# Attention over a graph on one core: the order of masks and copies, and the place of the output projection

**Profile.** One profiled execution on the slowest core, in us unless ns is written; L12 is line 12 of the kernel. 1 busy time (PEld: TensorE's weight loads), 2 busy tenths in 40 slices (PEclk: granted clock), 3 DMA queues, 4 the chain that ended last, 5 costly groups with the idle time before them and its releaser, 6 DMA issues.

```text
span 2243.8 us, 37962 instructions
## 1 busy us (share of the span) xinstructions
PE 1953.9 (87%) x9575; PEld 950.7 (42%) x9582; DVE 1656.1 (74%) x2686; ACT 1400.5 (62%) x2118; POOL 1378.1 (61%) x817
## 2 busy tenths in 40 slices
PE   4977676299999999999999999999999999999995
PEld 3543222144444444444444444444444444444442
DVE  2548996777776776777677677767767776776776
ACT  3214444376776676677667667766766776676773
POOL 0026997266766675666667566666756666665663
PEclk9979998599999999999999999999999999999997
DMA  7100000054454353445434344544435454444543
GB/s 188 38 0 0 0 0 1 9 103 84 86 102 76 75 96 74 92 82 102 77 75 93 74 94 80 102 77 77 91 74 98 77 102 79 80 89 77 98 80 70
DMA packets 635424, 166.90 MB, mean 74 GB/s; under 512 B 631920, under 2 KB 633200, under 8 KB 635376
## 3 DMA queue, kind: packets, MB, share of 16 engines
q1 hardware_dynamic: 628672, 160.90, 38.2%
q10 hardware_dynamic: 6704, 5.40, 0.8%
HBM read 13.13 MB, written 2.10 MB: 7 GB/s over the span
## 4 chain that ended last, share of the span: by engine, by line
PE 65%; issue 13%; DVE 8%; POOL 6%; SPq 4%; DMA 2%; ACT 1%; DVEq 1%; POOLq 0%; ACTq 0%
PE ps L819 17%; PE ps L849 11%; PE ps L845 10%; PE ps L830 8%; PE ps L863 5%; PE ps L879 3%; POOL adjT L1548 2%; PE ps L632 2%; DVE masked L1360 2%; DVE y_lo L1389 2%; PE ps L856 2%; POOL tmp_d L1544 2%; PE ps L870 2%; SPq L272 2%; SPq L269 1%
## 5 line engine op out<-in xcount | busy, mean ns | idle before, releaser
L1360 DVE CUSTOM_DVE_ANT_0 masked<-ps,adj_mask,cur_scale 128x1024 f32<-128x1024 f32 x576 | 736.6, 1279 | 41.4 <-PE ps L819 26.3
L1593 POOL TENSOR_TENSOR d_lo<-probs,d_hi 128x1024 f16<-128x1024 f32 x288 | 614.5, 2137 | 189.2 <-ACT d_hi L456 171.9
L1585 POOL TENSOR_SCALAR zm<-zc 128x512 f32<-128x512 f32 x144 | 276.4, 1919 | 431.9 <-issue 307.1
L1372 DVE COPY pt<-ps 128x1024 f32<-128x1024 f32 x288 | 352.5, 1224 | 255.6 <-PE ps L830 254.8
L447 ACT ACTIVATE probs<-masked,neg_max 128x1024 f32<-128x1024 f32 x288 | 329.9, 1145 | 282.4 <-DVE neg_max L1360 282.2
L447 ACT ACTIVATE probs<-masked,shift 128x1024 f32<-128x1024 f32 x288 | 328.2, 1140 | 145.1 <-PE ps L830 80.1
L819 PE MATMUL ps<-ax,y_hi 128*128 (+1 forms) x1152 | 345.6, 382 | 30.4 <-DVE neg_max L1360 28.9
L819 PE MATMUL ps<-ax,y_lo 128*128 (+1 forms) x1152 | 344.9, 381 | 0.0
L830 PE MATMUL ps<-ident,probs 128*128 128x128 f32 x2304 | 302.3, 274 | 38.9 <-DVE pt L1372 36.8
L456 ACT ACTIVATE d_hi<-probs 128x1024 f16<-128x1024 f32 x288 | 304.4, 1057 | 30.9 <-ACT probs L447 10.6
L830 PEld LDWEIGHTS ps<-ident,probs 128*128 128x128 f32 x2304 | 264.5, 141 | 114.6 <-DVE pt L1372 63.0
(11 more groups left out here) (252 smaller groups left out, 2306.3 us busy)
## 6 DMA issues: line engine op xcount, KB each, us to landing
pt_hi<-d_hi SPq DMA_TRANSPOSE x288, 3.2
pt_lo<-d_lo SPq DMA_TRANSPOSE x288, 3.3
adjT<-in_adjT ACTq DMA_DIRECT2D x8, 512.0 KB, 11.7
tmp_d<-in_adj SPq DMA_DIRECT2D x8, 512.0 KB, 3.4
x_nat<-in_x SPq DMA_DIRECT2D x8, 256.0 KB, 7.3
out<-x SPq DMA_DIRECT2D x4, 512.0 KB, 4.5
w_all<-in_WhT ACTq DMA_DIRECT2D x2, 256.0 KB, 6.1
w_out<-in_W_out ACTq DMA_DIRECT2D x2, 256.0 KB, 7.1
```

Source lines behind the costliest of these rows:

```text
L1360: nc.vector.tensor_tensor_reduce(out=masked[:, t % 2, :], in0=ps[:, 2 * (t % 2):2 * (t % 2) + 2, :].rearrange("p a b -> p (a b)"), in1=adj ...
L1372: nc.vector.tensor_copy(pt[:, :, t % 4 * P:t % 4 * P + P], ps[:, 4:6, :].rearrange("p a (m n) -> p (a m) n", n=P)).then_inc(s("copied"), 1)
L1585: g.tensor_scalar(zm[:, cc, :], zc[:, cc, :], 0.0, -0.99, ALU.min, ALU.mult).then_inc(s("zm"), 1)
L1593: g.tensor_tensor(d_lo[:, t, :], probs[:, t, :], d_hi[:, t, :], ALU.subtract).then_inc(s("d_lo"), 1)
```

**Starting point.**

| what | value |
|---|---|
| time, median of 3 runs (lowest to highest) | 2247.04 us (2246.75 to 2251.23) |
| the profiled execution: own time, span | 2245.62 us, 2243.8 us |
| TensorE matmuls (PE) busy | 1953.9 us, 87% |
| VectorE (DVE) busy | 1656.1 us, 74% |
| ScalarE (ACT) busy | 1400.5 us, 62% |
| GpSimd (POOL) busy | 1378.1 us, 61% |
| masks, L1360, x576 | 736.6 us busy, 1279 ns each |
| copies of turned tiles, L1372, x288 | 352.5 us busy, 1224 ns each |

**Computes.**

```python
def gat_layer(x, graph, W, b):
    h = x @ W
    s = jnp.einsum('bnd,bmd->bnm', h, h) * graph
    s = jnp.where(s == 0.0, NEG_INF, s)
    a = jax.nn.softmax(s, axis=2)
    return jnp.einsum('bnm,bmd->bnd', a, h) + b
heads = jax.vmap(lambda W, b: gat_layer(flow_x, graph, W, b))(Wh, bh)   # B, N = 8, 1024; 8 heads, 64 in, 128 out
cat = jnp.moveaxis(heads, 0, 2).reshape(B, N, H * D)
x = jax.nn.leaky_relu(cat, negative_slope=0.01)
out = gat_layer(x, graph, W_out, b_out)                                 # 1024 in, 64 out
```

**Change tried.** VectorE's masks go one tile further ahead: in step t it makes mask t + 2 (in steps 6 and 7 the first two of the next unit) before it copies turned tile t. The output projection moves from bank 7 in steps 4 and 5 to bank 4 in steps 0 to 3, two heads a step, and the special order of the unit behind it (`late`) falls away; TensorE waits for the projection's low parts before it turns tile 4. The third weighted-sum part of step 2 goes to step 1. The copies of turned tiles are all on VectorE before and after.

```diff
 # ScalarE
-    act.activation(high, ps[cc * F:cc * F + F, 7, :], ACT.Copy, scale=h_inv[cc * F:cc * F + F, :]).then_inc(s("h_hi"), 1)
+    act.activation(high, ps[cc * F:cc * F + F, 4, :], ACT.Copy, scale=h_inv[cc * F:cc * F + F, :]).then_inc(s("h_hi"), 1)
...
-                    if t == 0 and late:
-                        take_proj(v - 2, 1, out_unit)
-                    if t == (1 if late else 0) and not first:
+                    if t == 0 and not first:
                         take_y(v, 1)
-                    if t == 0 and not first:
                         take_sum(v - 1, 0)
...
                     if t == 4:
+                        if h_batch is not None:
+                            take_h(h_batch, 0)
+                            take_h(h_batch, 1)
...
-                    if t == 6 and h_batch is not None:
-                        take_h(h_batch, 0)
-                        take_h(h_batch, 1)
-                    if t == 7 and not first and h_batch is None:
+                    if t == 7 and not first:
                         take_proj(v - 1, 1, prev_out)
...
 # TensorE, make_h
                 if part == 0:
-                    pe.wait_ge(s("cat"), 2 * HEADS * q + 2 * HEADS + 2)
-                for h in range(HEADS // 2 * part, HEADS // 2 * part + HEADS // 2):
+                    pe.wait_ge(s("copied"), 4 * HEADS * q + 4 * HEADS + 4)
+                if part in (0, 3):
+                    pe.wait_ge(s("cat"), 2 * HEADS * q + 2 * HEADS + (2 if part == 3 else 0))
+                for h in (2 * part, 2 * part + 1):
                     for cc in range(2):
-                        last = nc.tensor.matmul(ps[cc * F:cc * F + F, 7, :], w_out[:, h, 0:F], cat[:, h, cc * HALF:cc * HALF + HALF],
+                        last = nc.tensor.matmul(ps[cc * F:cc * F + F, 4, :], w_out[:, h, 0:F], cat[:, h, cc * HALF:cc * HALF + HALF],
...
-                if part == 1:
+                if part == 3:
                     last.then_inc(s("h_made"), 2)
...
 # TensorE, unit
+                    if t < 4 and h_batch is not None:
+                        make_h(h_batch, t)
                     if t >= 6:
                         weigh(v, 0, t - 6, o)
                     elif t < 4 and not first:
-                        for cc, part in (((0, 2), (0, 3)), ((1, 0),), ((1, 1),), ((1, 2), (1, 3)))[t]:
+                        for cc, part in (((0, 2), (0, 3)), ((1, 0), (1, 1)), (), ((1, 2), (1, 3)))[t]:
                             weigh(v - 1, cc, part, prev_out)
                     if t >= BY_DMA:
+                        if t == BY_DMA and h_batch is not None:
+                            pe.wait_ge(s("h_lo"), 2 * h_batch + 2)
                         turn(v, t)
-                    if t == 0 and late:
-                        pe.wait_ge(s("z"), 2 * (v - 1))
-                        make_y(v, 1, o)
...
-                    if t == 4 and h_batch is not None:
-                        pe.wait_ge(s("y_out"), 2 * v + 3)
-                        make_h(h_batch, 0)
-                    if t == 5 and h_batch is not None:
-                        make_h(h_batch, 1)
-                    if t == (5 if h_batch is None else 6) and not first:
-                        if h_batch is not None:
-                            pe.wait_ge(s("h_lo"), 2 * h_batch + 2)
-                        elif last:
+                    if t == 5 and not first:
+                        if last:
                             pe.wait_ge(s("z"), 2 * v - 1)
...
-                    if t == (6 if h_batch is None else 7) and not first:
+                    if t == 6 and not first:
                         project(v - 1, 1, prev_out)
-                    if t == 7 and not last and h_batch is None:
+                    if t == 7 and not last:
...
 # VectorE, unit
-                    if t < 7:
-                        mask(v, t + 1)
+                    if t < 6:
+                        mask(v, t + 2)
                     elif not last:
-                        if not out_unit:
+                        if t == 6 and not out_unit:
...
-                        mask(v + 1, 0)
-                    if t == 6 and h_batch is not None:
+                        mask(v + 1, t - 6)
+                    if t == 4 and h_batch is not None:
                         take_h(h_batch, 0)
                         take_h(h_batch, 1)
-                    if t == 1 and late:
-                        take_y(v, 1)
...
-                    if t == (5 if h_batch is None else 6) and not first:
+                    if t == 5 and not first:
                         normalise(v - 1, 1)
...
             mask(0, 0)
+            mask(0, 1)
```

More of the change, by code:

```diff
@@ L494, in take_back, with unit @@
                 act.activation(x2[:, b], ps[:, 7, :].bitcast(FP16), ACT.Copy).then_inc(s("h_x2"), 1)
-            def unit(v, first=False, last=False, out_unit=False, h_batch=None, late=False, prev_out=None, next_out=None, back=()):
+            def unit(v, first=False, last=False, out_unit=False, h_batch=None, prev_out=None, next_out=None, back=()):
                 prev_out = out_unit if prev_out is None else prev_out
@@ L554, in _ @@
                 unit(q * HEADS + 1, h_batch=q - 1)
-                unit(q * HEADS + 2, late=True)
+                unit(q * HEADS + 2)
                 with act.Fori(3, HEADS + 1) as j:
@@ L558, in _ @@
             unit((B - 1) * HEADS + 1, h_batch=B - 2)
-            unit((B - 1) * HEADS + 2, late=True)
+            unit((B - 1) * HEADS + 2)
             with act.Fori((B - 1) * HEADS + 3, B * HEADS - 1) as v:
@@ L566, in _ @@
             unit(v0 + 1, out_unit=True, h_batch=B - 1, back=((0, 4),))
-            unit(v0 + 2, out_unit=True, late=True, back=((4, 5),))
+            unit(v0 + 2, out_unit=True, back=((4, 5),))
             unit(v0 + 3, out_unit=True, back=((0, 6), (4, 7)))
@@ L1395, in take_h, with unit @@
                 high, low = [ax[w, q, half] if isinstance(q, int) else ax[w, bass.ds(q, 1), half].squeeze(1) for w in (slice(0, F), slice(F, P))]
-                nc.vector.scalar_tensor_tensor(low, ps[cc * F:cc * F + F, 7, :], h_inv[0:F, :], high, ALU.mult, ALU.subtract).then_inc(s("h_lo"), 1)
-            def unit(v, first=False, last=False, out_unit=False, h_batch=None, late=False, prev_out=None, next_out=None, back=()):
+                nc.vector.scalar_tensor_tensor(low, ps[cc * F:cc * F + F, 4, :], h_inv[0:F, :], high, ALU.mult, ALU.subtract).then_inc(s("h_lo"), 1)
+            def unit(v, first=False, last=False, out_unit=False, h_batch=None, prev_out=None, next_out=None, back=()):
                 for t in range(T):
-                    if t < 7:
-                        mask(v, t + 1)
+                    if t < 6:
+                        mask(v, t + 2)
                     elif not last:
-                        if not out_unit:
+                        if t == 6 and not out_unit:
                             dve.wait_ge(s("masked"), 8 * v + 9)
@@ L1407, in unit @@
                             dve.wait_ge(s("cur_scale"), v + 2)
-                        mask(v + 1, 0)
-                    if t == 6 and h_batch is not None:
+                        mask(v + 1, t - 6)
+                    if t == 4 and h_batch is not None:
                         take_h(h_batch, 0)
                         take_h(h_batch, 1)
-                    if t == 1 and late:
-                        take_y(v, 1)
-                    early = {0: any(t_back == 0 for t_back, b in back), 4: h_batch is not None or any(t_back == 4 for t_back, b in back)}
+                    early = {0: any(t_back == 0 for t_back, b in back), 4: any(t_back == 4 for t_back, b in back)}
                     if t == 0 and early[0]:
@@ L1423, in unit @@
                         normalise(v - 1, 0)
-                    if t == (5 if h_batch is None else 6) and not first:
+                    if t == 5 and not first:
                         normalise(v - 1, 1)
                     if t == 0 and not first:
-                        if not late and not early[0]:
+                        if not early[0]:
                             take_y(v, 1)
```

**Predicted.** The prediction took TensorE to be busy nearly all the time, with its largest waits in a unit's second half; 26 us gained in steady units less 12 us at eight projections nets 14 us: 2233 us, 2207 to 2253 us in 8 of 10.

**Outcome.** The kernel needs nearly the same time, 0.39% more.

The kernel after takes 2258.0 us (median of 6 runs, 2254.15 to 2259.68), the kernel before 2247.86 us in the same rounds (6 runs, 2246.75 to 2252.14). The ratio is 1.0039, with a 95% interval of 1.0026 to 1.0052: slower by 0.4%, where 0.6% faster was forecast. The span of the profiled execution went from 2243.8 to 2252.3 us, at the same busy shares (TensorE 87%, VectorE 74%).

A forecast was written before the change was run, and what follows sets the result against it.

The forecast's parts named there:

- the price of the projection: Output projection, once in eight units: the change gives back about 1.5 us a batch, 12 us over eight projections.
- the stall: Before the turn of tile 4, TensorE waits for mask 6 and both low parts: some 2.6 us against 0.9 us.
- its own matmuls: Of the 8.1 us a batch for the projection, its two groups of 3.65 us, 7.2 us, stay.
- 0.4 us in a steady unit: Second half of a steady unit: mask 6 moves into VectorE's idle time, 0.4 us in some 64 units, 26 us.
- The gain at mask 6: Next unit's first scores: TensorE reaches them at about 1019.9 instead of 1020.34; taken as 0.4 us a unit.
- A rival in the prediction: Copies behind masks hold back turns of tiles 5 and 7 by 0.3 us each: 2271 us; chance of slower 0.18.
- the first half of a unit: There ScalarE's row of exponentials and high parts sets the step; it should stay as it is.
- the wait for the copy of tile 4: Before the turn of tile 5, TensorE's wait of 0.61 us grows by 0.2 us, as the copy starts later.
- the wait for mask 6: Before the next unit's first scores, TensorE's wait of 0.50 us goes.

**Why the prediction was wrong.**

The prediction was a gain of 0.6%, 2233 us, from 0.4 us in each of some 64 steady units (26 us) less 1.5 us in each of eight output projections (12 us). It came out 0.4% slower, 2258 us. The directions of both terms were right, and both sizes were off, each by some 11 to 13 us against the forecast.

- **The main cause of the loss** is the order of VectorE's work in the one unit of eight that also makes the output projection. The low parts (what VectorE still has to make of the projection's result, once ScalarE has made the high parts) stand behind mask 6, mask 6 cannot start before TensorE has made the scores of tile 6 in the same step, and TensorE may not go on to turn tile 4 without the low parts. TensorE idled 3.26 us there, and ran the next 3.3 us at a granted clock of 0.55. With the low parts moved ahead of mask 6, and nothing else changed, the kernel took 2226.5 us instead of 2258.0 us: the whole loss against the kernel before (10 us) and 21 us more.
- **The step that failed: the price of the projection.** The prediction saw the stall in advance, put it at some 2.6 us against 0.9 us of stall before, and took a loss of 1.5 us a batch. (Its own terms, 1.2 and 1.53 us, give 2.7 us, and less 0.9 us a loss of 1.8 us.) Measured, the projection's cost over steady units rose from 8.1 to 11.0 us, by 2.9 us: 23 us instead of 12 us over eight. The term that was mis-sized is the stall. With the low parts ahead of mask 6 the projection costs 7.0 us, about the 7.2 us that the forecast had for its own matmuls; so the low parts' place costs 4.0 us a batch, not 2.6 us. These are 3.26 us of idle time and 1.64 us of slow turn and scores behind it, less a wait of 0.93 us for the copy of tile 4 that the stall hides. The slow stretch the forecast had put at nothing; that it is the lower clock's, and follows from the idle time, was shown with 14 unused matmuls in the wait: the clock stayed at 1.00 and the kernel took 2250.4 us. And the stall was booked as a price of the change, where it was a price of one line's place.
- **The other step that failed: 0.4 us in a steady unit.** Units came 23.36 us apart instead of 23.57 us, 0.2 us less, so 13 us instead of 26 us. The gain at mask 6 came nearly as worked out, 0.35 us instead of 0.4 us: from the scores of tile 6 to the next unit's first scores 5.06 us instead of 5.41 us. The rest went in the next steps, where the copy of tile 6 now stands behind the next unit's mask 0 and holds back the turn of tile 7 by some 0.15 us. With that copy put ahead of the mask, units came 23.21 us apart, so this size is shown. A rival in the prediction named this mechanism, with 0.3 us each at the turns of tiles 5 and 7 on top of the forecast; at tile 7 it was half of that, and what tile 5 lost is within the 5.06 us.
- **Right:** the first half of a unit stayed as it was (9.07 us from the scores of tile 3 to those of tile 6 before, 9.08 us after; ScalarE shows no idle time in most of it, 1030.1 to 1038.4 in the trace after); the wait for the copy of tile 4 grew (0.61 to 0.93 us, by 0.3 us where 0.2 us was forecast) while the wait for mask 6 (0.50 us) went.
- **Not considered at all: the parts act on each other.** The masks two ahead alone, with the projection in its old place, took 2261.1 us: they gain 0.2 us a unit and lose more at the projection, where the low parts and the low part of y stand behind masks as well. The projection's new place alone, with masks one ahead and the weighted sum in its old step, took 2236.1 us, a gain of 0.6%. The moved weighted sum costs 0.8 us a unit when masks are one ahead (2279.3 us with the new place of the projection), and nothing when they are two ahead (2227.8 and 2226.5 us). The change thus put a part that gains together with one that takes that gain away.

What stays open: the kernel with the copies of tiles 6 and 7 ahead of the next unit's masks (2230.6 us) and the one that turns tile 4 before the scores of tile 6 (2244.3 us) settle at 23.4 us a unit. Why was read from their waits alone and not tested further.

**What to carry to other kernels.**

When an engine is made to work further ahead, look at every short operation that stands behind the longer-sighted one in its fixed order: the early operation may wait for something that is only made in the same step, and all behind it waits too. Put what another engine is waiting for ahead of it; here that one line was worth 31.5 us, three times what the whole change had lost, and with two more such moves (the copy of tile 6 ahead of the next unit's mask 0, and the projection's first matmuls behind the weighted sums that stood after them) the kernel took 2217.1 us. Price the rare unit (one of eight) as carefully as the steady one, and a stall of TensorE with the slower stretch that follows it.

**What the runs showed of the hardware.**

- TensorE's granted clock fell to 0.55 behind an idle stretch of 3.26 us (0.50 to 0.57 in all eight batches), and a turn and a set of scores then took 1.64 us longer. With 14 unused matmuls in that stretch the clock stayed at 1.00 and the kernel was 7.6 us faster: work for nothing paid.
- A shorter idle stretch did the same, but not always. Behind the same wait of 1.95 us in two batches of one kernel (masks two ahead, projection in its old place, low parts ahead of the masks) the granted clock was 1.00 in one and 0.57 in the other, whose batch was 1.6 us longer. With the masks two ahead alone it was 1.00 behind that wait in each of three batches. What decides between them was not tested.
